# A vision tower with routed experts: rows that stay in place, an earlier expert table, a reordered last loop and later shared products

### Which function is being tuned?

```python
shared_out = _swiglu(x, shared_gate_w, shared_up_w, shared_down_w)
logits = x @ gate_w
topk_ids = jnp.argmax(logits, axis=-1)
scores = jax.nn.sigmoid(topk_val)[:, None]
xs = x * scores
...
g = _grouped_mm(sorted_x, routed_gate_w, tokens_per_expert)
u = _grouped_mm(sorted_x, routed_up_w, tokens_per_expert)
d = _grouped_mm(jax.nn.silu(g) * u, routed_down_w, tokens_per_expert)
routed_out = d[inv]
return (shared_out + routed_out).reshape(b, s, h)
```

### What was edited?

- Finished rows are written back into the window that they came from (`xw[:, q, 0:D]`) in place of the ring of four buffers, so the wait for an older sum to have landed goes. The loop uses one buffer, `y_last`.
- `x3T` and `zB`, which lay in the lanes or beside them, move to buffers that are free by then, so that the lanes may be written as soon as the table is there. VectorE's copies for block 0 no longer wait for all `hidden` products; `hidden(5..7)` lie between them. ScalarE's wait for all of them goes too.
- In the table `hidden(3)` moves behind the entry of the feeds, and TensorE makes that entry after `shared_up(3)` in place of `shared_up(4)`, the second one after `shared_up(4)` in place of `shared_up(5)`.
- SyncE issues the second feed before it waits for the scatters. Range checks of values that are read from the table are left out but one.
- The shared down products: groups 0 and 1 before block 0, 2 in block 3, 3 and 4 in block 4, 5 to 7 in block 5 (before: 0 ahead of block 0, 1 in block 0, then two each in blocks 1 to 3). In block 5 VectorE adds them before it copies weights.
- In the loop TensorE transposes the window first and does the down strips second; VectorE copies gate and up weights, then evicts the rows, then copies the down weights. GpSimd fetches window 8 ahead of the loop, before the sum of block 6, and the loop fetches one window further ahead.

```diff
-        yw = quad[:, 0:YBUFS * D].rearrange("p (r d) -> p r d", r=YBUFS)
+        y_last = quad[:, 0:D]
-        oT = x3T = kz
+        oT = kz
+        x3T = qT
-        zB = flat5[:, 0:2 * HALF].rearrange("p (a n) -> p a n", a=2)
+        zB = quad[:, 0:2 * HALF].rearrange("p (a n) -> p a n", a=2)
...
+SHARED_FIRST = 2
+SHARED_AT = ((), (), (), (2,), (3, 4), (5, 6, 7), (), ())
+ROWS_FIRST = 5
...
             feed(entry(0), 0)
             second = entry(1)
+            feed(second, 1)
             sp.wait_ge(xs_sent, 16 * GROUPS)
-            window(0)
-            feed(second, 1)
-            for i in range(1, len(WINDOW_PARTS)):
+            for i in range(len(WINDOW_PARTS)):
                 window(i)
...
-            for n in range(2, 5):
+            for n in range(2, 4):
                 shared_up(n)
             pe.wait_ge(s["feeds_ready"], 1)
...
-            shared_up(5)
+            shared_up(4)
             pe.wait_ge(s["blocks_ready"], 1)
...
-            shared_down(0)
+            for g in range(SHARED_FIRST):
+                shared_down(g)
             pe.wait_ge(s["table_ready"], 1)
...
             with pe.Fori(0, more) as i:
+                pe.wait_ge(l_window_in, 16 * (i + 2))
+                xt(STILL).then_inc(s["l_xt_done"], 1)
                 pe.wait_ge(s["l_hT_ready"], i + 1)
...
                 down_strips(STILL % 2).then_inc(s["l_dn_done"], 1)
-                pe.wait_ge(l_window_in, 16 * (i + 2))
-                xt(STILL).then_inc(s["l_xt_done"], 1)
...
             dve.wait_ge(s["table_ready"], 1)
             need, where = weights_of(dve, 0)
-            hidden(7)
-            dve.wait_ge(s["hid_ready"], 2 * IC)
             dve.wait_ge(s["loaded"], need)
+            dve.wait_ge(s["xs_scaled"], GROUPS)
             copy_gate(where).then_inc(s["gatew_in"], 1)
+            hidden(5)
             copy_up(where).then_inc(s["upw_in"], 1)
-            shared_rows(0)
+            hidden(6)
             copy_down(where, 0).then_inc(s["copied_dve"], 1)
             need, where = weights_of(dve, 1)
+            hidden(7)
+            for g in range(SHARED_FIRST):
+                shared_rows(g)
...
                 mul().then_inc(s["hw_ready"], 1)
+                if q >= ROWS_FIRST:
+                    for g in SHARED_AT[q]:
+                        shared_rows(g)
...
                 if q >= 1:
                     dve.wait_ge(s["dn_done"], q)
-                    if q > YBUFS:
-                        dve.wait_ge(added[q - 1 - YBUFS], 16)
-                    y_evac((q - 1) % YBUFS).then_inc(s["y_ready"], 1)
+                    y_evac(xw[:, q - 1, 0:D]).then_inc(s["y_ready"], 1)
...
                 if r == 0:
                     pool.wait_ge(s["aim_ready"], 1)
                     pool.wait_ge(s["stored"], 16 * GROUPS)
+                if r == STILL - 1:
+                    pool.wait_ge(s["l_xt_done"], 1)
+                    window(STILL + 1)
                 pool.wait_ge(s["y_ready"], r + 1)
-                add_rows(r, added[r])
+                add_rows(r, added)
```

More of the change, by code:

```diff
@@ L37 @@
 WINDOW_PARTS = (0, 1, 3)
[L38 removed]
+BLOCKS = MAX_QUADS + 2
+SORTED = BLOCKS * 128
 SLOTS = 8
@@ L44 @@
 SPILLS = STILL + 1
-YBUFS = 4
+ROWS_FIRST = 5
+SHARED_FIRST = 2
+SHARED_AT = ((), (), (), (2,), (3, 4), (5, 6, 7), (), ())
 ROUND = float(2 ** 23)
 XROW = D + 1
+IN_TABLE = "VectorE bounds each entry when it makes the table"
 BQ0, BK0, LNS, LNB, AB, BQ1, BK1, B2, B1 = 0, 2, 4, 6, 8, 10, 12, 14, 30
@@ L195, in tower @@
         l_window_in = sem("l_window_in")
-        added = [sem(f"added{r}") for r in range(STILL)]
+        added = sem("added")
         pat_in = [sem(f"pat_in{i}") for i in range(4)]
@@ L298, in entry @@
                 row = table[0:1, FEED * n:FEED * (n + 1)] if isinstance(n, int) else table[0:1, bass.ds(n * FEED, FEED)]
[L299 to L301 removed]
+                _, (e, at, free) = nc.values_load_multi_w_load_instructions(row, engines=[sp.engine], min_val=0, max_val=(SLOTS - 1) * SLOT,
+                                                                              skip_runtime_bounds_check_because=IN_TABLE)
+                e = nc.s_assert_within(e, 0, EXPERTS - 1, skip_runtime_bounds_check_because=IN_TABLE)
+                return e, at, nc.s_assert_within(free, 1, MAX_QUADS + 1)
             def feed(of, lane):
@@ L613, in _ @@
             mm(records[:, :, LANES], tcol[0:64, 1:2], ident[0:64, bass.ds(LANES - 1, 16, LANES)], start=True, stop=True).then_inc(s["table_done"], 1)
-            for n in range(6, 2 * IC):
+            for n in range(5, 2 * IC):
                 shared_up(n)
@@ L886, in _ @@
             with act.Fori(0, more) as i:
+                need, where = weights_of(act, i + (STILL + 1))
                 act.wait_ge(s["l_ht_done"], i + 1)
                 hT_evac().then_inc(s["l_hT_ready"], 1)
-                need, where = weights_of(act, i + (STILL + 1))
                 act.wait_ge(s["loaded"], need)
@@ L1334, in _ @@
                 add_rows(STILL, s["l_added"])
-            for r in range(STILL):
-                pool.wait_ge(added[r], 16)
-            pool.wait_ge(l_window_in, 16 * (more + 1))
+                pool.wait_ge(s["l_xt_done"], i + 2)
+                pool.wait_ge(s["l_aim_ready"], i + 1)
+                window(i + (STILL + 2))
+            pool.wait_ge(added, 16 * STILL)
+            pool.wait_ge(l_window_in, 16 * (more + 2))
             pool.wait_ge(s["l_added"], 16 * (more + 1))
```

83 lines of the change are left out of this document (40 added, 43 removed).

### What did one profiled run look like?

The page is one execution under the profiler, slowest core; times in us unless marked ns, Lnnn a source line. Parts: engine busy times, 40 slices in busy tenths (PEclk is TensorE's granted clock), DMA queues, the critical chain, the costliest instruction groups (busy, mean ns, idle before and its releaser), DMA issues.

```text
span 350.4 us, 6874 instructions
## 1 busy us (share of the span) xinstructions
PE 300.3 (86%) x2484; PEld 213.8 (61%) x2484; DVE 206.3 (59%) x589; ACT 134.8 (38%) x309; POOL 56.0 (16%) x73
## 2 busy tenths in 40 slices
PE   1996979388899999999975999989899999964958
PEld 1774548277899999998963766665454555421322
DVE  0454684433465665665266699948739867645653
ACT  1021242243242242242233466529147545615650
POOL 0111000100110110110000001111711210442350
PEclk9999899879999999999997799999999999996996
DMA  7999991003364264053597200000389996899231
GB/s 291 397 435 426 410 316 48 2 0 111 131 241 151 91 239 147 34 181 129 233 353 285 85 2 2 6 4 0 86 299 395 394 354 251 336 358 397 49 46 17
DMA packets 13115, 67.73 MB, mean 193 GB/s; under 512 B 1738, under 2 KB 7322, under 8 KB 8986
## 3 DMA queue, kind: packets, MB, share of 16 engines
q1 hardware_dynamic: 11050, 64.28, 47.9%
q0 software_dynamic: 2032, 3.02, 4.1%
HBM read 61.38 MB, written 5.91 MB: 192 GB/s over the span
## 4 chain that ended last, share of the span: by engine, by line
PE 64%; issue 11%; DMA 10%; DVE 8%; ACT 3%; SPq 1%; DVEq 1%; POOL 1%; ACTq 0%
PE P L340 17%; PE P L460 8%; PE P L448 8%; PE P L628 7%; DMA arena<-experts_dram 7%; PE P L374 4%; PE P L484 4%; PE P L510 3%; PE P L436 2%; PE P L641 2%; DMA vrow<-sorted_x 2%; DMA arena<-patches_dram 2%; PE P L525 1%; DVE arena L996 1%; PE P L535 1%
## 5 line engine op out<-in xcount | busy, mean ns | idle before, releaser
L340 PE MATMUL P<-arena 128*104 128x256 f32 x288 | 73.5, 395 | 9.4 <-DMA arena<-patches_dram 7.1
L340 PEld LDWEIGHTS P<-arena 128*104 128x104 f32 x288 | 47.4, 176 | 22.4 <-issue 8.3
L1290 POOL TENSOR_TENSOR rstd<-var,mhalf 104x1 f32<-104x1 f32 x40 | 21.9, 548 | 210.5 <-DVE var L919 210.5
L628 PE MATMUL P<-arena,cols 128*32 128x512 f32 x288 | 37.3, 664 | 11.1 <-ACT cols L849 9.1
L824 ACT ACTIVATE arena<-arena 128x1024 f32 x31 | 31.5, 1051 | 21.2 <-SPq L325 9.1
L460 PE MATMUL P<-arena 128*128 128x104 f32 x256 | 29.9, 275 | 2.4 <-ACT arena L764 2.4
L460 PEld LDWEIGHTS P<-arena 128*128 128x128 f32 x256 | 29.7, 192 | 3.1 <-issue 1.4
L448 PEld LDWEIGHTS P<-arena 128*128 128x128 f32 x256 | 29.8, 192 | 1.2 <-issue 0.7
L448 PE MATMUL P<-arena 128*128 128x104 f32 x256 | 29.8, 275 | 0.5 <-issue 0.5
L628 PEld LDWEIGHTS P<-arena,cols 128*32 128x32 f32 x288 | 9.1, 120 | 32.6 <-issue 19.1
L764 ACT ACTIVATE arena<-P,arena 128x104 f32<-128x104 f32 x64 | 17.0, 348 | 27.7 <-PE P L448 27.7
(11 more groups left out here) (200 smaller groups left out, 480.3 us busy)
## 6 DMA issues: line engine op xcount, KB each, us to landing
arena<-experts_dram SPq DMA_DIRECT2D x22, 1536.0 KB, 8.4
arena<-experts_dram SPq DMA_DIRECT2D x8, 2048.0 KB, 12.7
arena<-patches_dram SPq DMA_DIRECT2D x4, 624.0 KB, 6.3
sorted_x<-arena SPq DMA_DIRECT2D x1, 2056.0 KB, 35.2
arena<-shared_dram SPq DMA_DIRECT2D x1, 1536.0 KB, 32.4
arena<-w_dram SPq DMA_DIRECT2D x1, 1024.0 KB, 9.8
out_dram<-arena SPq DMA_DIRECT2D x1, 1024.0 KB, 33.7
out_dram<-h POOLq DMA_DIRECT2D x8, 104.0 KB, 4.9
```

Source lines behind the costliest of these rows:

```text
L340: last = mm(P[b][0:a.shape[1], col:col + D], a, rhs(c), start=(c == 0), stop=(c == chunks - 1))
L628: last = mm(P[b][part, :], xT[:, c, part], weights(u)[:, c * INNER:(c + 1) * INNER], start=(c == 0), stop=(c == DC - 1), tile_position=(0, ...
L1290: nc.gpsimd.tensor_tensor(rstd[:, :], var[:, :], mhalf[:, :], ALU.pow).then_inc(s["rstd_ready"], 1)
```

### How long did it take before?

| | |
|---|---|
| median of three executions | 354.88 us (352.35 to 355.7) |
| profiled execution | 352.22 us, its span 350.4 us |
| TensorE busy | 300.3 us (86%) |
| VectorE busy | 206.3 us (59%) |
| ScalarE busy | 134.8 us (38%) |
| GpSimd busy | 56.0 us (16%) |
| mean granted TensorE clock | 0.951 |
| chain that ended last, share of the span | TensorE 64%, issue 11%, DMA 10%, VectorE 8%, ScalarE 3% |
| from the first feed's issue to the end of the span | 255.2 to 350.4 us |

### What happened to the run time?

Run time went down by 1.1%.

Eighteen executions of each kernel: before 354.91 us (352.35 to 355.92), after **351.55 us** (347.48 to 353.83). The ratio is 0.9892, with a 95% interval of 0.9864 to 0.992. The forecast was 350.1 in 344.5 to 356.0. The profiled execution of after took 351.12 us, its span 349.4; TensorE is busy in 303.4 us of it (87%).

A forecast was written before the change was run, and what follows sets the result against it. No one engine bounds it: TensorE's pace, through block copies, sets the last feed; GpSimd's sums are late next. The profiled span of 350.4 becomes 345.6, minus 4.8 us; 354.88 - 4.8 = 350.1 us, range 344.5 to 356.

The forecast's parts named there:

- Table and block 0: Start: table ready near 253.2 instead of 255.48, but block 0's strips at 265.75, 1.9 us later than before.
- Blocks 0 to 4: Four fewer down products between blocks 0 and 5: 36.6 us instead of 42.0, block 5 at 302.4, 3.5 us earlier.
- Feeds: Weight feeds 7 to 13: feed 7 issued at 287.6, last landing near 319.4, 7.2 us earlier.
- Stores and sums: GpSimd's queue: last store at 311.95, first sum at 317.25, 13.7 us later; six sums take 12.5 us, to 329.7.
- Loop: Kernel's end: window 8 issued at 330.0, down strips take 3.6 us at the low clock, last sum 338.2, end 345.6.
- the prediction's chain: Late path: last store, six sums, window 8, block 7's down strips, last sum, landing and drain; end at 345.6.
- the sums don't bind: Rival at GpSimd's sums: window 8 lands in time, feeds and TensorE set the end; 344.9 us, chance 0.17.
- the start is late: Rival at block 0: last scatter lands 5.3 us later, window 0 at 268.2, all shifts 3.4; 352.8 us, 0.26 with its alternative.
- The other half: Same rival's alternative: feed 7 lands as late as before (298.5), holding block 5 for 2.0 us; 352.8 us, shared chance 0.26.
- VectorE's copies lock the sums out: Rival at GpSimd's sums: last store lands after 7.7 us, six sums take 2.95 each; slower, 362.5 us, chance 0.12.
- the rule of the Trainium skill: Weighed for the sums, not adopted: every sum beside VectorE's copies waits for their end; end near 347.5 instead of 345.6.

The follow-up runs named there:

- the feeds behind: Changed kernel, but SyncE waits for the scatters and issues window 0 ahead of the first two feeds: 350.96 us, ratio 0.9889.
- second profile of after: Profile of the changed kernel, unchanged, timed again beside two later variants: 351.13 us, ratio 0.9894, stage 114.6 us.
- the table back: Changed kernel with the order of the table's making as before the change: 353.03 us, ratio 0.9957.
- window 8 sooner: Changed kernel with GpSimd fetching window 8 ahead of the sum of block 3 instead of block 6: 349.23 us, ratio 0.9857.
- eviction sooner: The window apart version of the changed kernel, with VectorE's up copies moved behind the eviction of block 7: 348.39 us, ratio 0.9811.
- down first: Changed kernel with TensorE's loop order as before, block 7's down strips ahead of window 8's transposes: 349.44 us, ratio 0.9885.
- no sums: Changed kernel with the sums of blocks 0 to 5 left out: 348.49 us, stage 110.6 us.
- window apart: Changed kernel; SyncE fetches window 8, ScalarE evicts first, VectorE's targets and GpSimd's further window come ahead of the last eviction and sum: 350.02 us, ratio 0.9897.

### Why was the prediction right, step by step?

Times of after are brought to the prediction's scale by subtracting 3.2 us.

*Table and block 0.* Entry for the feeds 249.1 (forecast 249.2), table 253.15 (253.2), block 0's strips 265.0 (265.75). Right. The first feed, at 250.8 (forecast near 252), was 4.4 us sooner than before and gained nothing that the times show, as the run with the feeds behind has it.

*Blocks 0 to 4.* 36.56 us from block 0 to block 5, forecast 36.6; block 5 at 301.5 (302.4). Right, and so is feed 7 at 287.0 (287.6).

*Feeds: the step that failed.* "Feeds 8 to 13 follow at 4.0 to 4.2 us" should have put the last landing at 319.4; it came at 322.2, 4.4 us sooner than before instead of 7.2 (5.6 in the second profile of after). The release did come sooner: feed 9 left 0.3 us after feed 7 had landed, where before it waited 2.9 us for block 4. But the first three feeds of that lane then took 8.65, 7.81 and 9.67 us instead of 6.95, 7.44 and 8.94. From feed 7 on the transfers fill most of the DMA engines' time (0.93 of it, 348 GB/s), before and after alike, and the stretch lasted 33 to 36 us in every profile. So blocks 3 and 4 set its start and not its length; that the DMA engines set the length is read from these shares, since no run changes what they carry. The gain that reaches block 7 is that of feed 7, 4.6 us: block 7 began 3.6 and 5.6 us sooner in the two profiles of after.

*Stores and sums.* Last store 311.5 (forecast 311.95). First sum 319.35 against 317.25: from the last store's issue to the first sum it took 7.9 us (7.0 of them to the landing) instead of the 5.3 assumed. The six sums took 11.75 us with their gaps against 12.5; their mean is 1.71 us, not 1.78. Mechanism right, the two sizes off in opposite directions.

*Loop.* Window 8 issued at 330.5 (330.0), transposes at 334.2 (332.9), since it took 3.6 us from issue to TensorE instead of 2.9. The down strips took 2.6 us, not 3.6: only their second part fell at the lower clock (1.2 against 2.4 GHz). Here is the granted clock after, of the stretch around block 6 and of two around the down strips:

```profile
318.40:325.20 6.80, 5.75 (x28) 1.38 (x32) 3.98 (x8) 3.98 (x6) 2.34 (x2) 0.50 0.84 306
...
337.80:338.90 1.10, 1.10 (x25) 0.67 (x28) 1.10 (x3) 1.10 (x3) 0.00 (x0) 0.99 0.81 104
338.90:342.20 3.30, 3.30 (x28) 1.17 (x24) 2.27 (x5) 1.91 (x2) 1.12 (x2) 0.50 0.03 7
```

Last sum 338.4, forecast 338.2. It landed in 4.0 us, not 4.7, and then a term that the prediction did not have: GpSimd now fetches one more blank window behind the last sum. That lands 0.9 us after the sum, and the program waits for it before its drain. End at 346.2, forecast 345.6.

So the path was right, and the end was right to 0.6 us (0.9 in the second profile of after), in part because the failed step lay behind the sums, as the prediction's chain has it: a last feed 2.8 us later than forecast cost nothing there. On the chain the errors cancel, and that is luck. Late: first sum 2.1, window 8 from issue to TensorE 0.75, blank window 0.9, drain and around 0.2. Early: six sums 0.75, window 8's issue 0.85 (it starts at 333.74, before the sixth sum's row ends at 334.31; the forecast put it 0.3 behind), down strips 1.0, eviction 0.05, landing 0.7. That leaves 0.6. The time itself came 1.45 us over the forecast: the medians give 3.4 us of gain for the 4.8 forecast, the stage 4.2.

*The rivals.* That the sums don't bind is refuted by the run without them (4.0 us). That the start is late was half true: the last scatter landed 5.2 us later, nearly the 5.3 named, but window 0 reached TensorE just as its products ended. With the table back it came late, by 0.96 us. The other half, that feed 7 lands as late as before and holds block 5, is refuted: it landed 2.9 us sooner, at 295.6, and TensorE began block 5 without a wait. That VectorE's copies lock the sums out is refuted: VectorE copied from 326.67 to 332.37 almost without a break, and the sums of 326.45 and 328.39 took 1.64 and 1.72 us and ended inside that stretch; the two ahead of them, with VectorE idle, took 1.69 and 1.60. So sums do not wait for the end of a whole row of copies, as the prediction read the rule of the Trainium skill, "SBUF — State Buffer", in "SBUF: two separate sides". The Trainium skill has there the loser blocked for one whole instruction, here one copy of 0.69 us; these sums can't show whether any was held that long.

*What each part is worth.* Taken back one at a time, in stage time of one profile each: the later shared products 3.0 us, the rows that stay in place 2.8, the table's order 1.6 (not clear of scatter), the feeds' head start nothing in time. They overlap, since the ring only hurts where the products are late. The runs with window 8 sooner and with the eviction sooner had stages 2.0 and 3.4 us shorter than after: that much the new order of the end still left. No run takes back the range checks or the buffers that moved, so what they are worth is not shown.

### What carries over to other kernels?

When a chain of transfers follows on a wait, read how full the DMA engines are in it before you credit a sooner release to every link: here the release moved the start, and 35 us of transfers stayed 35 us. Check a wait that the profile infers against the program: a sum that seemed to wait for the feeds stood behind other sums. Work that is put off until a gap must be followed to what waits for it: the shared products moved out of the feeds' way and into the sums' way, through stores of which the last took 7 us to land. A fetch that an engine issues behind its own queue of sums is late with the whole queue; giving it to an idle queue and putting evictions before copies, with two smaller moves, won 2.7 us more on top of the change's 3.4.

### What did the runs show of the hardware?

- Indirect scatters beside two feeds of 1.5 MB landed 5.2 us later than without: the wait behind them is 7.16 us after, 1.97 with the feeds held back.
- Issue to landing of the eight 104 KB stores of `h`: 2.4 to 7.7 us before, with a median of 4.9; 3.9 to 8.6 after, with a median of 5.9. Six of those after fall behind the issue of feed 7, where the DMA engines were 93% busy, and took 5.0 to 8.6 us, the last 7.0; before, two fell there and took 4.0 and 4.4.
- TensorE's strips after short idle times ran at either clock level, or changed from one to the other. Before block 6: 3.64 us behind 0.32, 0.79, 1.53 and 1.68 us of idle time (down first, eviction sooner, no sums, window apart), 5.34 behind 1.93 (window 8 sooner), 6.47 behind 3.08 (after). But block 7 ran at 3.64 us behind 3.30 (eviction sooner, granted clock 1.00) and at 6.57 behind 2.77 (down first, 0.55). So the idle time just before does not settle it, and this moves a profile by up to 3 us.
